# Three layer norms moved from VectorE to ScalarE, with one ScalarE table set for exponential and logarithm

### Which function is being tuned?

```python
h = layernorm(x) * (1 + ca) + sa                   # first norm
xn = (h - mean(h)) * rsqrt(var(h) + 1e-5) * g + b  # second norm
u, z = split(xn @ Win.T); u = silu(conv(u))
dtr, Bm, Cm = split(u @ Wx.T)
dt = softplus(dtr @ Wdt.T + bdt)
for t: hs = exp(dt[t] * A) * hs + (dt[t] * u[t]) * Bm[t]; y[t] = hs @ Cm[t]
y = (y + u * Dp) * silu(z) @ Wout.T                # forward and flipped
x = x + ga * (h + y_fwd + y_bwd)
h = layernorm(x) * (1 + cb) + sb                   # third norm
x = x + gb * expert_attention(h)
```

### What does the change do?

The normalising passes are issued on ScalarE as `x * rs + (-mean * rs)`; GpSimd's `power` also makes the second operand. The softplus runs one channel tile at a time instead of four tiles at once. The table set `natural_log_exp_and_others` is preloaded at the start and after each SiLU. `TABLE` is replaced: its first rows for TensorE are shown, and all rows of it differ in places.

```diff
 TABLE = """
 PE
- 0|  / W:0.1 / W:0.2 / W:0.3 yT:3.0-
- 1| yT:3.1- / yo:3.0- / yT:3.2- yo:3.1- /
+ 0|  / W:0.2 /  / C:0 W:0.3
+ 1| yT:3.0- / yT:3.1- / yo:3.0- yT:3.2- / U:1.1
...
+EXP_LN = "natural_log_exp_and_others"
...
@@ -582,6 +583,7 @@
         mvh = sb("mvh", [P, NT, 2])
         mvl = sb("mvl", [P, NT, 2])
         rsx = sb("rsx", [P, 4, NT])
+        nmx = sb("nmx", [P, 3, NT])
         ve = sb("ve", [P, 4, NT])
         rw = sb("rw", [P, NT, NE])
         attn = sb("attn", [P, HD])
@@ -1056,9 +1058,30 @@
             act.activation(cT, cT, ACT.Silu).then_inc(s_ac, 1)
             act.activation(simsq, simraw, ACT.Square).then_inc(s_ac, 1)
             act.activation(sgate[:], sgate[:], ACT.Sigmoid)
+            act.preload_act_table_set(EXP_LN)
             for i in range(2):
                 ins = act.activation(aneg[i][:], aneg[i][:], ACT.Exp)
             ins.then_inc(s_ac, 1)
+
+            def normalise(dst, src, w, i, s_end):
+                for t in range(4 * i, 4 * i + 4):
+                    ins = act.activation(dst[:, t, :], src[:, t, :], ACT.Identity, bias=nmx[:, w, t:t + 1],
+                                         scale=rsx[:, w, t:t + 1])
+                ins.then_inc(s_end, 1)
+
+            def p_n(b, s, i, *_):
+                act.wait_ge(s_pw, done(b, 1, 0))
+                need(act, s_pb, done(b - 1, 4, 3))
+                normalise(bufh, bufx, 0, i, s_pn)
+
+            def p_xn(b, s, i, *_):
+                act.wait_ge(s_pw2, done(b, 2, i))
+                normalise(xnt, bufh, 1, i, s_pxn)
+
+            def l_n(b, s, i, bk, tn, seg):
+                act.wait_ge(s_pw3, done(b, 1, 0))
+                act.wait_ge(s_pb, 4 * B if seg == "epilogue" else done(b + 1, 4, 3))
+                normalise(bufh, x2f, 2, i, s_ln)
 
             def p_T(b, s, i, bk, tn, seg):
                 act.wait_ge(pe_["p_T"], done(b, 4, i))
@@ -1110,14 +1134,11 @@
                 act.activation(dtb[:, s % 2, j, :], bk[0][:], ACT.Abs, bias=bias)
                 act.activation(dub[:, s % 2, j, :], bk[0][:], ACT.Relu, bias=bias).then_inc(tk_["D"], 1)
 
-            def se(b, s, k, bk, tn, seg):
-                v = dtb[:, s % 2]
-                act.wait_ge(tk_["D"], done(b, 16, 4 * s + 3))
+            def sp_(b, s, j, *_):
+                v = dtb[:, s % 2, j, :]
+                act.wait_ge(tk_["D"], done(b, 16, 4 * s + j))
                 act.activation(v, v, ACT.Exp, scale=-1.0).then_inc(s_sp0, 1)
-
-            def sl_n(b, s, k, bk, tn, seg):
-                v = dtb[:, s % 2]
-                act.wait_ge(s_sp0, done(b, 4, s))
+                act.wait_ge(s_sp0, done(b, 16, 4 * s + j))
                 act.activation(v, v, ACT.Ln, bias=one[:, 0:1]).then_inc(s_sp1, 1)
 
             def Z(b, s, j, bk, tn, seg):
@@ -1193,7 +1215,8 @@
                 act.activation(dec[r % DRING][:], dtb[:, s % 2, j, :], ACT.Exp,
                                scale=aneg[s // 2][:, j, n:n + 1]).then_inc(s_dec, 1)
 
-            walk("ACT", act, {"p_T": p_T, "U": U, "V": V, "sl": sl, "W": W, "X": X, "C": C, "D": Dt, "se": se, "sn": sl_n, "Z": Z,
+            walk("ACT", act, {"p_n": p_n, "p_xn": p_xn, "l_n": l_n,
+                       "p_T": p_T, "U": U, "V": V, "sl": sl, "W": W, "X": X, "C": C, "D": Dt, "sp": sp_, "Z": Z,
                        "zs": zs, "l_T": l_T, "l_sq": l_sq, "l_ge": l_ge, "a_T": a_T, "E": E, "PT": PT, "OT": OT},
                  core, lambda: None)
 
@@ -1230,9 +1253,12 @@
 
                 t0, t1 = NT // parts * i, NT // parts * (i + 1)
                 wait_apart(pool, (s_in_, done(b, parts, i)))
+                pool.tensor_scalar(nmx[:, w, t0:t1], mv[:, t0:t1, 0], -1.0, None, ALU.mult)
                 pool.tensor_scalar(ve[:, w, t0:t1], mv[:, t0:t1, 1], EPS, None, ALU.add).then_inc(s_mid, 1)
-                pool.wait_ge(s_mid, done(b, parts, i))
-                pool.tensor_tensor(rsx[:, w, t0:t1], ve[:, w, t0:t1], mhalf[:, 0:t1 - t0], ALU.pow).then_inc(s_end, 1)
+                pool.wait_ge(s_mid, done(b, 2 * parts, 2 * i))
+                pool.tensor_tensor(rsx[:, w, t0:t1], ve[:, w, t0:t1], mhalf[:, 0:t1 - t0], ALU.pow).then_inc(s_mid, 1)
+                pool.wait_ge(s_mid, done(b, 2 * parts, 2 * i + 1))
+                pool.tensor_tensor(nmx[:, w, t0:t1], nmx[:, w, t0:t1], rsx[:, w, t0:t1], ALU.mult).then_inc(s_end, 1)
 
             def p_pw(b, *_):
                 power(mvx, 0, b, s_aggx, s_pwv, s_pw)
@@ -1280,7 +1306,7 @@
                                        vecs[back][:, 2, :].unsqueeze(2).broadcast_to([P, J, P]), ALU.mult)                        .then_inc(s_dg, 1)
 
             def ad(b, s, j, *_):
-                pool.wait_ge(s_sp1, done(b, 4, s))
+                pool.wait_ge(s_sp1, done(b, 16, 4 * s + j))
                 pool.tensor_tensor(dtb[:, s % 2, j, :], dtb[:, s % 2, j, :], dub[:, s % 2, j, :], ALU.add)\
                     .then_inc(s_ad, 1)
 
@@ -1387,29 +1413,13 @@
                     ins = dve.bn_aggr(mv[:, t, :], stx[:, t, :])
                 ins.then_inc(s_ag, 1)
 
-            def normalise(dst, src, mv, w, i, s_end):
-                for t in range(4 * i, 4 * i + 4):
-                    ins = dve.tensor_scalar(dst[:, t, :], src[:, t, :], mv[:, t, 0:1], rsx[:, w, t:t + 1],
-                                            ALU.subtract, ALU.mult)
-                ins.then_inc(s_end, 1)
-
             def p_st(b, *_):
                 dve.wait_ge(s_x, 16 * (b + 1))
                 stats(bufx, mvx, b, s_stx, s_aggx)
 
-            def p_n(b, s, i, *_):
-                dve.wait_ge(s_pw, done(b, 1, 0))
-                need(dve, s_pb, done(b - 1, 4, 3))
-                normalise(bufh, bufx, mvx, 0, i, s_pn)
-
             def p_st2(b, s, i, *_):
                 dve.wait_ge(s_ph, done(b, 4, 2 * i + 1))
                 stats(bufh, mvh, b, s_sth, s_aggh, 2, i)
-
-            def p_xn(b, s, i, *_):
-                dve.wait_ge(s_pw2, done(b, 2, i))
-                normalise(xnt, bufh, mvh, 1, i, s_pxn)
-
 
             def yT(b, s, k, bk, *_):
                 back, half, lo = unit(s)
@@ -1430,11 +1440,6 @@
             def l_st(b, *_):
                 dve.wait_ge(s_yadd, done(b, 16, 15))
                 stats(x2f, mvl, b, s_stl, s_aggl)
-
-            def l_n(b, s, i, bk, tn, seg):
-                dve.wait_ge(s_pw3, done(b, 1, 0))
-                dve.wait_ge(s_pb, 4 * B if seg == "epilogue" else done(b + 1, 4, 3))
-                normalise(bufh, x2f, mvl, 2, i, s_ln)
 
             def l_lg(b, s, _k, bk, tn, seg):
 
@@ -1578,9 +1583,9 @@
                 if not (seg == "first" and r < READ):
                     read_out(b, r - READ)
 
-            walk("DVE", dve, {"p_st": p_st, "p_n": p_n, "p_st2": p_st2, "p_xn": p_xn, "yT": yT, "yo": yo,
+            walk("DVE", dve, {"p_st": p_st, "p_st2": p_st2, "yT": yT, "yo": yo,
                        "l_st": l_st,
-                       "l_n": l_n, "l_lg": l_lg, "l_gt": l_gt, "q": q, "S": S, "PV": PV, "FO": FO},
+                       "l_lg": l_lg, "l_gt": l_gt, "q": q, "S": S, "PV": PV, "FO": FO},
                  core, lambda: [read_out(B - 1, q) for q in range(SLOTS - READ, SLOTS)])
```

More of the change, by code:

```diff
@@ L95 @@
 PE
- 0|  / W:0.1 / W:0.2 / W:0.3 yT:3.0-
- 1| yT:3.1- / yo:3.0- / yT:3.2- yo:3.1- /
[L98 to L159, removed]
+ 0|  / W:0.2 /  / C:0 W:0.3
+ 1| yT:3.0- / yT:3.1- / yo:3.0- yT:3.2- / U:1.1
+ 2|  /  / yo:3.1- / yo:3.2- yT:3.3- yo:3.3-
@@ new lines @@
+ 3| Va:1.0 Z:0.0 /  / V:1.0 Z:0.1 / U:1.2
+ 4|  /  / Va:1.1 / l_T.0-
+ 5| V:1.1 l_T.1- / Z:0.2 /  / l_T.2-
+ 6| l_T.3- Va:1.2 /  / V:1.2 / l_lg-
+ 7|  / U:1.3 Va:1.3 /  / q.0- V:1.3 q.1-
+ 8| q.2- /  / Xa:1 X:1 / W:1.0
+ 9|  /  / D:1.0 q.3- /
+10|  / D:1.1 q.4- / C:1 / U:2.0
+11|  / D:1.2 q.5- / q.6- q.7- / W:1.1 q.8-
+12|  / U:2.1 /  / q.9-
+13| q.10- /  / q.11- / q.12-
+14| q.13- / D:1.3 / q.14- / Z:0.3
+15|  / q.15- / W:1.2 / q.16-
+16|  / q.17- /  / q.18- W:1.3
+17| q.19- yT:0.0 / yT:0.1 q.20- yo:0.0 / q.21- /
@@ new lines @@
+18| q.22- / Va:2.0 V:2.0 /  /
+19|  / q.23- Va:2.1 / V:2.1 / U:2.2
+20| q.24- /  /  / q.25- Va:2.2
+21|  / q.26- V:2.2 yT:0.2 /  / U:2.3
+22| q.27- /  / U:3.0 / Va:2.3 V:2.3 q.28-
+23|  /  / q.29- / q.30-
+24| q.31- / yo:0.1 Xa:2 X:2 /  /
+25| D:2.0 q.32- / q.33- / q.34- D:2.1 C:2 / q.35-
+26| q.36- /  / q.37- / yo:0.2 q.38-
+27| q.39- / D:2.2 /  / q.40- q.41- yT:0.3
+28| Z:1.0 / q.42- yo:0.3 / Z:1.1 / q.43- Z:1.2
+29| q.44- / D:2.3 W:2.0 / W:2.1 /
+30| q.45- /  / q.46- q.47- / q.48-
+31|  / Z:1.3 / W:2.2 q.49- / q.50-
@@ new lines @@
+32| q.51- q.52- /  / q.53- q.54- / q.55-
+33| q.56- q.57- yT:1.0 W:2.3 yT:1.1 /  / Va:3.0 / yo:1.0
+34|  /  / V:3.0 / q.58-
+35| q.59- / yT:1.2 yo:1.1 / U:3.1 / U:3.2
+36| q.60- /  / q.61- / q.62- q.63-
+37|  / a_T.0- / a_T.1- a_T.2- / a_T.3- S.0-
+38|  / yT:1.3 PT.0- PV.0- / Z:2.0 Z:2.1 OT.0- S.1- / FOa.0- FO.0- PT.1-
+39| S.2- Va:3.1 / Va:3.2 /  / V:3.1 PV.1-
+40| V:3.2 /  / OT.1- yo:1.2 / FOa.1- FO.1- PT.2-
+41|  / PV.2- S.3- / U:3.3 / OT.2-
```

(194 more changed lines are left out.)

126 lines of the change are left out of this document (68 added, 58 removed).

### What does the profiler show before the change?

How to read it: one execution, slowest core, us unless ns; L and a number is a source line. 1 busy time by engine, 2 the same in 40 slices (tenths; PEclk the granted TensorE clock), 3 DMA queues, 4 the chain that set the end, 5 groups by cost and what they waited for, 6 DMA issues and landing times. The chain is left out here.

```text
span 5180.5 us, 76515 instructions
## 1 busy us (share of the span) xinstructions
PE 4204.0 (81%) x20784; PEld 3027.5 (58%) x20784; DVE 4668.2 (90%) x6640; ACT 2621.8 (51%) x4272; POOL 3526.4 (68%) x2929
## 2 busy tenths in 40 slices
...
GB/s 64 38 40 36 44 48 45 59 49 47 42 44 53 50 45 42 48 49 47 48 48 49 47 51 43 42 56 54 44 40 49 49 48 49 43 48 44 42 31 17
DMA packets 149247, 237.09 MB, mean 46 GB/s; under 512 B 19592, under 2 KB 70792, under 8 KB 147376
## 3 DMA queue, kind: packets, MB, share of 16 engines
...
...
## 5 line engine op out<-in xcount | busy, mean ns | idle before, releaser
L1337 POOL TENSOR_TENSOR binp<-dub,brow 128x512 f32<-128x512 f32 x2048 | 2583.9, 1274 | 904.7 <-DVE hst L1576 790.3
L1193 ACT ACTIVATE dec<-dtb,aneg 128x512 f32<-128x512 f32 x2048 | 1406.3, 691 | 1607.4 <-DVE hst L1576 1590.8
L1038 PE MATMUL hT<-ident,hst 128*128 128x128 f32 x8192 | 1325.6, 298 | 597.6 <-DVE hst L1576 370.0
L1038 PEld LDWEIGHTS hT<-ident,hst 128*128 128x128 f32 x8192 | 1029.9, 152 | 1074.9 <-issue 559.2
L1556 DVE SCALAR_TENSOR_TENSOR acc<-hT,ct,acc 128x512 f32<-128x512 f32 x2048 | 1489.4, 727 | 20.4 <-PE hT L1038 19.9
L1576 DVE TENSOR_TENSOR_SCAN hst<-dec,carry,binp 128x512 f32<-128x512 f32 x1024 | 1306.3, 1276 | 82.0 <-ACT dec L1193 55.5
L1576 DVE TENSOR_TENSOR_SCAN hst<-dec,binp 128x512 f32<-128x512 f32 x1024 | 1244.3, 1215 | 127.7 <-POOL binp L1337 76.9
L976 PE MATMUL side<-wexp,h2T 128*128 128x192 f32 x3776 | 695.0, 332 | 39.7 <-DMA wexp<-in_wqkv 14.6
L976 PEld LDWEIGHTS side<-wexp,h2T 128*128 128x128 f32 x3776 | 619.0, 193 | 79.0 <-issue 45.4
L877 PE MATMUL side<-upad,cdiag 128*128 128x512 f32 x1024 | 484.0, 599 | 9.7 <-ACT us L1081 9.7
L1508 DVE SCALAR_TENSOR_TENSOR bufh<-side,rw,bufh 128x192 f32<-128x192 f32 x886 | 321.8, 411 | 11.7 <-PE side L976 11.7
(11 more groups left out here) (224 smaller groups left out, 4520.6 us busy)
## 6 DMA issues: line engine op xcount, KB each, us to landing
brow<-b_scratch SPq DMA_DIRECT2D x512, 256.0 KB, 3.2
...
hyt<-partial_scratch SPq DMA_DIRECT2D x128, 128.0 KB, 2.9
...
```

Source lines behind the costliest of these rows:

```text
L1038: mm = pe.transpose(hT[hbank(q)][:, j * P:(j + 1) * P], hst[:, i % 2, j, t * P:(t + 1) * P], ident[:])
L1193: act.activation(dec[r % DRING][:], dtb[:, s % 2, j, :], ACT.Exp, scale=aneg[s // 2][:, j, n:n + 1]).then_inc(s_dec, 1)
L1337: pool.tensor_tensor(binp[:, r % RING, :], dub[:, s % 2, j, :], brow[:, i % BROWS, :], ALU.mult)\
```

### How fast was the old version?

| | before |
|---|---|
| time, median of 3 runs | 5176.52 us (5173.44 to 5176.92) |
| the profiled execution: time; span | 5182.47 us; 5180.5 us |
| VectorE (DVE) busy | 4668.2 us, 90% |
| TensorE (PE) busy | 4204.0 us, 81% |
| GpSimd (POOL) busy | 3526.4 us, 68% |
| ScalarE (ACT) busy | 2621.8 us, 51% |

### What did the forecast say?

The prediction took VectorE to bound the kernel. Its terms summed as 5176.5 - 160 (norms) - 22 (softplus) + 15 (TensorE and new order) = about 5009 us; it predicted 5,005 us, between 4,955 and 5,075.

### Faster or slower?

| | before | after |
|---|---|---|
| time, median of 4 runs | 5176.72 us (5173.44 to 5187.36) | 5030.34 us (5024.40 to 5033.89) |
| the profiled execution: span | 5180.5 us | 5032.0 us |
| VectorE busy; not busy | 4668.2; 512.3 us | 4481.7; 550.3 us |
| ScalarE busy | 2621.8 us | 2661.5 us |

What follows compares the result with a forecast made beforehand.

Steps and rivals of the forecast that it cites:

- VectorE bounds the kernel: Steady loop: in a 610 us stretch about one image VectorE is busy 581.2 us, TensorE 511.2, GpSimd 438.8, ScalarE 326.6.
- about seven eighths, 160 us, lie on the path: Normalising passes leaving VectorE, 183.3 us: all but the first image's start and last image's end sit between scans; 160 us gained.
- contrary case: ScalarE waits in its normalising and softplus pieces, decay comes late: 200 us lost, about 5,220 us; slower given 0.05.
- ScalarE's load stays as it is: On ScalarE, 192 normalising passes at about 0.4 us add 77 us; 63 fewer table loads of 1.28 us remove 81 us.
- 20 to 25 us: VectorE's decay waits, 57.1 us in six images: shorter softplus pieces on ScalarE give back perhaps a third, this much in all.
- I put 15 us on that and the new order: Loss of 15 us: TensorE, 511 of about 587 us instead of 610, has less slack for in-order pieces; plus new order.

### Why was the prediction right, and where it was wrong?

The prediction was 5,005 us, between 4,955 and 5,075, and the measured 5,030 us lies in that range. The cause that it named, VectorE relieved of the norms, is one of two. That the number came so near is luck: the gain from the norms was 81 us smaller than forecast and the gain from the order 71 us larger.

The outcome has two main causes of like size. Moving the three norms off VectorE gave 74 us in the old order with nothing else changed (5,103.3 against 5,177.6 us for the kernel before) and 79 us in the new order (5,030.3 against 5,109.3 us with the norms put back). The newly searched order gave 66 us with the norms on ScalarE (5,096.2 to 5,030.3 us) and 56 us with them on VectorE (5,165.7 to 5,109.3 us). The softplus by tile and the shared table set gave 12 us alone (5,165.7 us). In steps from the kernel before, 12 + 56 + 79 = 147 us are the whole gain; the sum of the forecast had 22 for the softplus, -15 for the order and TensorE, and 160 for the norms.

- **VectorE bounds the kernel: right.** With the passes still on VectorE, but in a form that took 97 us off its busy time and with everything else as before, the kernel was 111 us faster.
- **Of the 183 us of normalising passes, "about seven eighths, 160 us, lie on the path": this step failed.** The move gave 74 to 79 us. VectorE's busy time did fall, by 167 us with the norms moved alone. But its idle time rose by 83 us (512.3 to 595.2), so the span fell by half of what left. In the new order the same balance is 148.5 us of work off and 71 us of waits on. The prediction took what leaves the bounding engine for what leaves the span. Its sum left out that the receiving engine takes its pieces in order: ScalarE came to a third norm 6.15 us before GpSimd had its operands, and the decay behind it was 2.61 us late. The prediction had kept this mechanism, a late decay, for its contrary case, at 1.3 us for each of 22 pieces an image and 200 us in all; it named no row for the 1.3 us, and its sum of 5,009 us with these 200 is 5,209 and not the 5,220 that it gives. It was at work here too, at a smaller size: with the norms alone moved, the decay waits rose by 47 us. The waits for GpSimd's input tile rose by another 38.5 us, and the prediction has no term for them.
- **"ScalarE's load stays as it is": nearly.** A pass takes 0.59 us there, not 0.4, and 0.52 us of busy time, so 99 us came instead of 77; 64 loads of 1.28 us, 82 us, went as forecast; the softplus in four pieces costs 92.4 + 79.2 us where the passes over 2,048 columns cost 64.1 + 61.2. These rows add up to 63 us more; ScalarE as a whole is busy 40 us more, since neighbouring instructions overlap. With half the span idle this matters less than where its pieces stand.
- **"20 to 25 us" from shorter softplus pieces: half.** The edit alone gave 12 us; the decay wait went from 91.0 to 84.7 us. In the whole change that wait is 95.6 us, since the norms ahead of decays brought back more than the shorter pieces took: with them put back on VectorE it was 63.3 us.
- **"I put 15 us on that and the new order": the sign was wrong.** That 15 us was a loss, for the new order and for TensorE, whose pieces would have less slack. TensorE's part is there: VectorE stood idle for it 277 us after and 234 us before. The order, though, is a gain of 56 to 66 us. Comparing the whole change in both orders, the traces show where: VectorE idles 550.3 us and not 592.1, with its waits for decay and input 154 us and not 229, partly given back at other waits; and it is busy 20 us less. The last comes in large part from two gate steps of the experts, run eight times each, that no longer meet GpSimd's instructions. Their means are 1,055 and 872 ns in the old order and 227 and 228 ns in the new, 12 us in all. With the norms on VectorE, the new order shortened the passes in the same way, from 183.4 to 154.2 us. Which pieces of the order bring the shorter waits stays open: taking the slots of the norm chains alone over into the old order made it 32 to 36 us slower (5,096.2 to 5,132.0 us, on two chips whose times of the kernel before differ by 3.5 us). One of the two gate steps in the old order and in the new (min/median/max in ns):

```profile
L1467 DVE TENSOR_SCALAR bufx<-bufx x8: 227/1172/1174, 715.8 to 4885.5; 128x128 f32<-128x128 f32 x8
```

```profile
L1467 DVE TENSOR_SCALAR bufx<-bufx x8: 226/226/229, 716.2 to 4825.5; 128x128 f32<-128x128 f32 x8
```

The granted clock of TensorE also rose, from 0.898 over the whole execution to 0.922. It is not seen to have brought the gain, as VectorE stood idle for TensorE longer after than before.

The norms' 183 us on VectorE were themselves a mixture that the prediction did not take apart. A pass took 0.40 us where it met no GpSimd instruction and 1.3 us at the median of two of the three groups. In a form that also sums its result, which leaves out the subtraction of the mean, all passes took 0.47 us plus 0.08 for the read of the sum, 95 us in all, and the kernel took 5,069.6 us. So at least 88 us of the 183 were waiting for a running GpSimd instruction, and not work (an estimate from 192 passes of 0.40 us gives 107 us). The Trainium skill, "SBUF — State Buffer", section "Who interferes with whom", says that such an operation can take a port pair that it shares with GpSimd, exclusively for a whole instruction, and that the form which also writes its accumulator can't; the trace agrees on both, by those numbers.
